# Making the values of heads 4 to 7 in chains inside attention instead of in the stage ahead of it, in a fused attention and feed-forward kernel

### Which function is being tuned?

```python
# x: 16 x 2048 x 1024 float32; 16 heads of 64
q, k, v = (split_heads(layernorm(x) @ W) for W in (Wq, Wk, Wv))
scores = einsum('bnqd,bnkd->bnqk', q, k) + position_bias      # bias by bucketed distance
hidden = einsum('bnqk,bnkd->bnqd', softmax(scores), v)
x = x + merge_heads(hidden) @ Wo
h = gelu(bitlinear(layernorm(x), w1))       # 1024 -> 4096, weights ternary, inputs int8-like
x = x + bitlinear(h, w2)                    # 4096 -> 1024
```

### What was edited?

The front stage makes the values of heads 0 to 3 only (256 columns per matmul instead of 512). Eight further chains in attention make those of heads 4 to 7, so there are 80 chains instead of 72. The repeating list of passes grows from 32 to 96 steps: the first 32 are the old ones with 40 chunks (five phases), the next two stretches of 32 hold 48 chunks (six phases) each. The value blocks of head pair 2 wait for the chain that makes their values.

```diff
 PASSES = """
     .. 1a 1a 1b 3b 2A .. 2a 1a 2b 1a 2b .. 1a 1a 1a
     1a 2b 2B 1a 3a 1B 1b 1b 1b .. 2a 2a 1b 1b 1b 1b
+    .. 2a 2a 1b 2b 1B 2a 1a 1a 2b 2B 1a .. 2a 1a 2b
+    2B 2a 2a 2b 1b 1B 2a 2a 2b 2B 2a 1a 1a 2b 1b 1B
+    .. 2a 2a 1b 2b 1B 2a 1a 1a 2b 2B 1a .. 2a 1a 2b
+    2B 2a 2a 2b 1b 1B 2a 2a 2b 2B 2a 1a 1a 2b 1b 1B
 """.split()
...
 CHAIN_LEFT = ([("qk", _u, _v) for _u in range(1, HP) for _v in range(8)]
-              + [("v", _u, _v) for _u in (2, 3) for _v in range(8)])
+              + [("v", _u, _v) for _u in (1, 2, 3) for _v in range(8)])
...
-    _word = FIRST_PASSES[_i] if _i < len(FIRST_PASSES) else PASSES[_i % 32]
+    _word = FIRST_PASSES[_i] if _i < len(FIRST_PASSES) else PASSES[_i % 96]
...
-                        mm = T.matmul(bank[2 + tt % 4], ln1T[:, dc, 128 * tt:128 * (tt + 1)],
-                                      wv[0][:, dc, :], start=(dc == 0), stop=(dc == 7))
+                        mm = T.matmul(bank[2 + tt % 4][:, 0:256], ln1T[:, dc, 128 * tt:128 * (tt + 1)],
+                                      wv[0][:, dc, 0:256], start=(dc == 0), stop=(dc == 7))
...
-                                                  wv[1][rows64, mv, 256 * (u - 2):256 * (u - 1)],
+                                                  wv[u // 2][rows64, mv,
+                                                             256 * (u % 2):256 * (u % 2 + 1)],
...
-                            if k % 2 == 0 and qg == 0 and hp in (4, 6):
+                            if k % 2 == 0 and qg == 0 and hp in (2, 4, 6):
                                 T.wait_ge(pj_copied, chain_copied(b, "v", hp // 2, kt // 2))
...
-                    S.copy(vt[:, tt, 0:8 * VW].rearrange("p (h c) -> p h c", c=VW)[:, :, 0:64],
-                           bank[2 + tt % 4].rearrange("p (h c) -> p h c", c=64)
+                    S.copy(vt[:, tt, 0:4 * VW].rearrange("p (h c) -> p h c", c=VW)[:, :, 0:64],
+                           bank[2 + tt % 4][:, 0:256].rearrange("p (h c) -> p h c", c=64)
...
-                            out=vd[:, tt, 0:8 * VW].rearrange(
+                            out=vd[:, tt, 0:4 * VW].rearrange(
                                 "p (h c) -> p h c", c=VW)[:, :, 0:64],
-                            in0=bank[2 + tt % 4].rearrange("p (h c) -> p h c", c=64),
-                            in1=farratio[:, 0:8].unsqueeze(2).to_broadcast([128, 8, 64]),
+                            in0=bank[2 + tt % 4][:, 0:256].rearrange("p (h c) -> p h c", c=64),
+                            in1=farratio[:, 0:4].unsqueeze(2).to_broadcast([128, 4, 64]),
```

### What did one profiled run look like?

The page is one execution under the profiler, slowest core; times in us unless marked ns, Lnnn a source line. Parts: engine busy times, 40 slices in busy tenths (PEclk is TensorE's granted clock), DMA queues, the critical chain, the costliest instruction groups (busy, mean ns, idle before and its releaser), DMA issues.

```text
span 2203.2 us, 45204 instructions; the slowest of 8 cores (2182.6 to 2203.2 us)
## 1 busy us (share of the span) xinstructions
PE 2092.7 (95%) x14966; PEld 1099.7 (50%) x15002; DVE 1268.5 (58%) x2518; ACT 1360.1 (62%) x1510; POOL 447.2 (20%) x586
## 2 busy tenths in 40 slices
PE   4899999999889999999989999999998999999997
PEld 2455555555454444444434666656654444444443
DVE  6467678888368788885313333333335876555431
ACT  4689999999864323332314999999996433332331
POOL 1012223333312112220110222323231211111000
PEclk9999999999999999999999999999999999999999
DMA  9587757766466656555670111111015663344322
GB/s 237 136 195 209 208 129 184 185 185 179 91 174 160 152 139 171 164 161 122 118 149 15 26 28 28 31 26 29 19 44 154 163 159 99 107 117 114 91 77 67
DMA packets 269628, 266.83 MB, mean 121 GB/s; under 512 B 196528, under 2 KB 221536, under 8 KB 269152
## 3 DMA queue, kind: packets, MB, share of 16 engines
q1 hardware_dynamic: 228096, 147.50, 28.1%
q0 software_dynamic: 40496, 114.98, 19.3%
q10 hardware_dynamic: 816, 1.47, 0.2%
HBM read 184.48 MB, written 47.69 MB: 105 GB/s over the span
## 4 chain that ended last, share of the span: by engine, by line
PE 81%; DMA 7%; DVE 4%; issue 3%; ACT 2%; DVEq 1%; POOL 1%; ACTq 0%; POOLq 0%; SPq 0%
PE PS L1072 20%; PE PS L1056 19%; PE PS L1019 16%; PE PS L918 8%; PE PS L948 8%; PE PS L898 4%; PE PS L957 2%; PE PS L832 2%; DMA wch<-w1t_in 2%; PE PS L850 1%; DMA wch<-w2t_in 1%; DMA xr<-x_dram 1%; ACT ew L1166 1%; DMA den<-oTu 1%; PE PS L983 1%
## 5 line engine op out<-in xcount | busy, mean ns | idle before, releaser
L1166 ACT ACTIVATE ew<-PS 128x1024 bf16<-128x1024 f32 x1024 | 981.7, 1028 | 78.7 <-PE PS L918 66.8
L1175 ACT ACTIVATE h<-PS,sxc 128x512 bf16<-128x512 f32 x256 | 174.0, 686 | 472.7 <-PE PS L1072 461.2
L1072 PE MATMUL PS<-w1q,xqT 128*128 128x512 fp8e4 x2048 | 447.2, 379 | 0.0
L1056 PE MATMUL PS<-w2q,hqT 128*128 128x512 fp8e4 x2048 | 446.6, 379 | 0.0
L918 PE MATMUL PS<-qT,kT 64*128 64x512 bf16 x2048 | 434.7, 380 | 7.4 <-ACT ew L1166 2.0
L1019 PE MATMUL PS<-ew,vt 64*65 64x512 bf16 (+3 forms) x2560 | 404.5, 346 | 10.4 <-DVE oTu L1365 9.7
L1019 PE MATMUL PS<-ew,vd 64*65 64x512 bf16 (+3 forms) x2304 | 360.0, 343 | 9.2 <-DVE ew L1473 8.7
L948 PE MATMUL PS<-ln1T,wqk 64*128 64x512 bf16 x1792 | 353.9, 377 | 7.4 <-DVE kT L1310 3.3
L1072 PEld LDWEIGHTS PS<-w1q,xqT 128*128 128x128 bf16 x2048 | 200.4, 98 | 241.6
L1056 PEld LDWEIGHTS PS<-w2q,hqT 128*128 128x128 bf16 x2048 | 200.4, 98 | 241.6
L1473 DVE TENSOR_TENSOR ew<-ew,tab 128x436 bf16<-128x436 bf16 (+2 forms) x352 | 159.0, 456 | 215.1 <-ACT ew L1166 214.9
(11 more groups left out here) (113 smaller groups left out, 1582.9 us busy)
## 6 DMA issues: line engine op xcount, KB each, us to landing
wch<-w1t_in SPq DMA_DIRECT2D x64, 512.0 KB, 5.8
wch<-w2t_in SPq DMA_DIRECT2D x64, 512.0 KB, 4.6
ln1T<-x_in POOLq DMA_DIRECT2D x32, 512.0 KB, 5.7
x_dram<-ln1T POOLq DMA_DIRECT2D x32, 512.0 KB, 3.7
xr<-x_dram POOLq DMA_DIRECT2D x64, 256.0 KB, 4.8
y_out<-xr POOLq DMA_DIRECT2D x64, 256.0 KB, 5.2
recB<-rec_dram POOLq DMA_DIRECT2D x62, 256.0 KB, 3.7
wqk<-wqk_in POOLq DMA_DIRECT2D x16, 512.0 KB, 7.5
```

The costliest lines, as they stand in the source:

```text
L1056: mm = T.matmul(bank[4 + e], hqT[n % 2][:, j, :], w2q[:, j, 512 * e:512 * (e + 1)], start=(j == 0), stop=(j == 31))
L1072: mm = T.matmul(bank[hg % 4], xqT[:, dc, 128 * t:128 * (t + 1)], w1q[:, hg, dc, :], start=(dc == 0), stop=(dc == 7))
L1166: S.activation(out=ew[i % NEW].rearrange("p a c -> p (a c)"), in_=PS[:, 1024 * (i % 2):1024 * (i % 2 + 1)], func=AF.Exp, bias=-SHIFT, scal ...
L1175: S.activation(out=h[n % 2][:, 512 * hg:512 * (hg + 1)], in_=bank[hg % 4], func=AF.Gelu, bias=0.0, scale=sxc[:, n:n + 1]).then_inc(f1_gelu, 1)
```

### What were the times without the change?

| | before |
|---|---|
| median of 3 runs (all) | 2216.25 us (2192.27, 2216.25, 2534.93) |
| profiled execution, time | 2204.76 us |
| its span on the slowest core (6) | 2203.2 us (cores 2182.6 to 2203.2) |
| PE, ACT, DVE busy | 2092.7 (95%), 1360.1 (62%), 1268.5 (58%) us |
| granted clock of the cores | 0.989 to 0.994 |

### What did the forecast say?

The prediction took TensorE to bound the batch 1 front, ScalarE its attention, and neither engine to be full in batch 0 attention. Fronts -13 and -10 us, attentions +7 and +10 us gave -6 us: 2199 us, range 2178 to 2226 us.

### What happened to the run time?

The kernel now needs 1.5% more time.

The changed kernel is slower by 1.5%: the ratio of times is 1.0152, its 95% interval 1.0088 to 1.0216. Its profiled execution took 2231.4 us against 2204.8 us before, and its slowest core has a span of 2229.9 us against 2203.2 us. Executions in which one die ran at a lower granted clock, up to 2572 us long, are left out of all ratios.

The account below looks back on a forecast made before the run.

Parts of the forecast that it names:

- Front of batch 1, -13 us forecast: Front stage, batch 1: TensorE-bound value matmuls run 25.6 us; half the columns should take some 12.8 us, gaining about 13 us.
- TensorE has 0.037 us a step to spare: Attention, batch 1: TensorE needs 0.918 us a step against ScalarE's 0.955 us, so ScalarE decides the path.
- 7 us for all of this: Attention, batch 1: six phases exceed ScalarE by 0.017 us a step, 5 us over some 300 steps; 7 us with unevenness.
- 2 us for all unevenness: Attention, batch 1: the allowance for unevenness that raised the cost of the denser steps from 5 to 7 us.
- Front of batch 0, -10 us forecast: Front stage, batch 0: early values hide behind row loads and turning, so 10 of the 13 us were counted as gained.
- Attention of batch 0, +10 us forecast: Attention, batch 0: neither engine is full and extra TensorE work mostly adds, 10 us of the 13.9 us of chunks.
- The way to the other side: Whole kernel: TensorE-bound attentions return all 27.8 us, batch 0 front gives only 5 us, table products are delayed; about 2218 us.
- the delayed table products: Attention, in the slower case: denser steps delay table products on VectorE by a few us more.

### Why the prediction failed

It forecast 2199 us, 6 us less than the profiled 2204.8 us: -13 and -10 us for the fronts of batch 1 and 0, +7 and +10 us for their attentions. The kernel became 1.5% slower (2231.4 us), with -13.2, -0.3, +25.2 and +18.9 us for these stages. The step that failed is the cost of the added work in attention of batch 1, where ScalarE was taken to set the pace. Point by point:

**Front of batch 1, -13 us forecast: right.** The mechanism was right too: the stage went from 50.5 to 37.3 us, and of this some 11.8 us lie between the second tile's end and the projections, where value matmuls follow one another, and 1.6 in the first two tiles.

**The step that failed first: "TensorE has 0.037 us a step to spare".** This was the room that TensorE was thought to have below ScalarE's 0.955 us per exponential. The prediction took 0.955 us as ScalarE's own pace, because 28 of them stood in the timeline without a gap, and set TensorE's average of 4.25 slots, 0.918 us, below it. But 0.955 us is a mean of exponentials that start 0.90 to 1.09 us apart, and the long ones waited for TensorE: a row lasts 1.02 us or more, so such waits leave hardly a gap. Where a kernel had no chain work left, the exponentials started every 0.904 us (median; 32 steps in 29.3 us). TensorE needed 29.4 us of slots per 32 steps in the kernel before, ScalarE 0.904 x 32 = 28.9 us, and the stretches took 31.0 us, so neither engine's work covered the other's. From scores to scores a step of four slots took 0.866 us and one of five 1.082 us (medians of batch 1), which is their slots and no more, so TensorE seldom waited in them; it had room in steps of three, whose 0.65 us of slots took 0.868 us. The new list went the other way: of the first 480 steps, 226 have five slots where 146 had, and 55 have three or fewer where 50 had.

**The second half of the same step: two averages were compared and the longer one taken as the time.** A step is one unit of scores with the other work that TensorE does beside it. The scores of a unit wait for the exponential of the unit two before it, so steps of two or three slots (0.43 or 0.65 us) tend to end in a wait for ScalarE, and a step of five (1.08 us) tends to make ScalarE wait; little of either is made up for by the other. Over its slots the kernel before took 1.6 us in each 32 steps, and the changed kernel 33.7 - 31.2 = 2.5 us in its dense stretches of 48 chunks.

**Main cause of the measured outcome.** In attention ScalarE does not cover TensorE's work, and in two of three stretches of 32 steps the change packed that work closer, six phases in place of five. The two attentions became 44 us longer, the two fronts only 13.5 us shorter. This is shown by giving the new list of passes to the kernel before, with its front and its 72 chains unchanged: with the same total work the attentions took 12.4 and 16.7 us longer, and the kernel took 1.0114 of its time (1.0018 to 1.0209). The lighter stretches later gave little back: a stretch with no chunk took 29.3 us, against 29.9 us with 16 chunks before, as ScalarE's pace bounds it. In the changed kernel the attentions took 18.9 and 25.2 us longer. By the count of slots, the 25.2 us of batch 1 split into 13.9 us for 64 more slots of 0.2165 us and 11.3 us of waits. 11.0 us went away with two edits together (attention 523.9 us): releasing the PSUM bank of a chain of values after VectorE's first copy took 7.2 us off when done alone, and placing three chunks in the steps that have no value block took 3.3 us off alone. What stayed is 14.2 us, close to the 13.9 us of slots; that it is these slots is counted and not tested by itself. The prediction had 7 us for all of this.

**Why the bank waits grew.** With six phases in 32 steps most phases start in the step right behind the end of the last one: 50 of the 79 starts looked at, against 14 of 71 before. Where the chain that ended was one of values, VectorE reads the bank twice (0.69 and 0.68 us) before the next phase may write it. There were 2 such starts per batch before and 15 after, at 0.57 us each over the slots in batch 1, and 0.16 us with the bank released after the first read. The prediction had 2 us for all unevenness and no term for these waits.

**Front of batch 0, -10 us forecast, -0.3 us measured.** Three things ate the 13 us of matmul time. First, the first eight value tiles gave nothing: most come every 3.1 us in both kernels on core 7 (some 3.5 us where the clock was low), behind ScalarE's scaling and copying of the rows. Half of the 13 us was at stake there, and the prediction took off only 3. Second, TensorE lost its full clock there: it had stood idle for 3.8 us ahead of 49.8 us and then worked in bursts of 1 to 2 us, and the granted clock of core 7 was 0.55 and 0.60 in the two slices from 50 to 70 us, so it ran mostly at the lower of its two levels, 1.2 GHz; in the kernel before the same slices had 0.97 and 1.00. A projection of 16 matmuls took 6.47 us instead of 3.61 us:

```profile
62.28 6.47 PE L854 MATMUL PS<-ln1T,wqk 128*128 128x512 bf16 x16 [1.35 <-ACT ln1T L1115]
...
80.72 3.61 PE L854 MATMUL PS<-ln1T,wqk 128*128 128x512 bf16 x16 [1.35 <-ACT ln1T L1115]
```

The first eight tiles took 43.9 us instead of 40.7 us (medians of the cores). Six cores had such a stretch, 17.1 us at the lower level, and took 43.4 to 44.7 us; the two others had 3.4 us of it and took 39.0 and 41.0 us. With the value matmuls at 512 columns again, half of them thrown away, the tiles took 40.6 us and the clock stayed at 1.00 in those slices: the narrower matmuls cost the clock. All executions profiled say the same: a stretch of 17.1 us stands on 24 of 32 cores with the narrow matmuls and on none of 24 with the wide ones. The Trainium skill, page "TensorE: Matmul & The Clock Gate", section "What's actually happening", says that the array is throttled by default and that activity releases it; the traces agree, with 0.55 and 0.60 granted where the matmuls had half the columns against 1.00 with the wider ones.

Third, the time from the first of the last eight tiles to the second half of the bias table went from 13.9 us only to 9.5 us, though the matmuls of these tiles took 7.6 us: the table's second half then waited for a transfer, which starts when the first half is done and takes 10.15 us on core 7. The chain of waits of that core in the changed kernel shows it:

```profile
84.33 4.31 PE PS L805 x16
89.17 10.15 DMA tp<-g_dram
99.56 6.37 PE PS L805 x12
```

That second half itself took 6.0 to 7.4 us on four cores, with the clock down once more (0.72 from 100 to 110 us on core 7), against 4.3 us before. From the first row turn to the first exponential the front took 78.4 us instead of 80.7 us, and a start that was 0.3 us later and the spread of the cores hid most of that.

**Attention of batch 0, +10 us forecast, +18.9 us measured.** The direction was right and the argument (extra TensorE work mostly adds) too, but by the same count the 64 slots came back at full length, 13.9 us where 10 was taken, and 5.0 us of waits came on top, for which there was no term; packing the list closer alone, with no slot added, had cost 12.4 us there. The two edits together (bank released early, three chunks in the steps without a value block) took 6.5 us off; what makes the rest of its waits, with VectorE summing and rounding the weights at the same time, was not separated and stays open.

**The way to the other side** that the prediction named, 2218 us, had the right mechanism (attention already bound by TensorE, the slots coming back in full) and left out the waits for PSUM banks that the denser packing makes; the 5 us that it gave the front of batch 0 were 0.3 us, and the delayed table products that it counted did not show.

**A note on busy time.** The Trainium skill, page "Perfetto Trace Analysis", section "Identifying the Most-Contended Engine", warns that TensorE's matmul busy share does not tell how near it is to its limit, but takes occupancy as a fair measure for ScalarE. The first half agrees with these traces: TensorE is busy for 30.83 of 30.86 us with 136 slots (29.4 us) in it. The second is off by some 5% here: ScalarE is busy for 30.50 of the same 30.86 us, as if it were at its limit, while 32 exponentials fit in 29.3 us where TensorE has less to do; the measurement decides.

### What carries over to other kernels?

Two engines in lockstep with a short look-ahead need not run at the longer of their two averages; here both were below 29.5 us per 32 steps and the pair took 31.0 us. So sum the work step by step, and take the pace of each engine from a stretch where the other has little to do, not from the stretch in question. Work moved under a "covered" stage is free only as far as each step has room, and packing the same work closer can cost more than a lighter stretch later gives back. When pipelined phases close up, look at what releases their buffer, since a copy that a gap used to hide comes onto the path.

### What was not expected of the hardware?

- Halving the columns of matmuls that were not on the path cost clock: a median of 20.5 us at 1.2 GHz ahead of attention instead of 3.4 us, and back to 3.4 us with the wide matmuls.
- An exponential of 128 x 1024 lasts 1026 ns in the rows, but they start every 0.904 us when nothing else holds them; rows without a gap between them do not show whether ScalarE or its supplier sets the pace.
